# Fused cross-attention and expert feed-forward: operand rows on other partitions, padded small matmuls, written-out turns, and some transfers on GpSimd's queue

**Profile.** The page is one execution under the profiler, slowest core; times in us unless marked ns, Lnnn a source line. Parts: engine busy times, 40 slices in busy tenths (PEclk is TensorE's granted clock), DMA queues, the critical chain, the costliest instruction groups (busy, mean ns, idle before and its releaser), DMA issues.

```text
span 250.0 us, 5494 instructions
## 1 busy us (share of the span) xinstructions
PE 206.2 (82%) x1610; PEld 135.1 (54%) x1610; DVE 171.8 (69%) x456; ACT 148.1 (59%) x277; POOL 92.5 (37%) x171
## 2 busy tenths in 40 slices
PE   0630887868969998899699699888989999999993
PEld 0310565535646675576466477454656666666661
DVE  6465898628759887789659678336967596767762
ACT  7445055636547583585465476875767866656560
POOL 7259507925337455356426446642102000000000
PEclk9999999979999997999979999999999999999999
DMA  3296533561541362643633620000000010010011
GB/s 100 70 321 101 91 60 34 72 76 35 80 72 41 78 79 41 80 65 45 78 53 43 64 53 5 28 4 23 3 3 1 0 42 1 3 42 0 5 37 42
DMA packets 23732, 12.93 MB, mean 52 GB/s; under 512 B 4696, under 2 KB 23400, under 8 KB 23712
## 3 DMA queue, kind: packets, MB, share of 16 engines
q1 hardware_dynamic: 23616, 12.65, 29.6%
q0 software_dynamic: 96, 0.03, 0.1%
HBM read 3.86 MB, written 1.05 MB: 20 GB/s over the span
## 4 chain that ended last, share of the span: by engine, by line
PE 48%; DMA 17%; SPq 15%; DVE 7%; issue 7%; ACT 4%; POOL 0%; DVEq 0%; POOLq 0%
DMA sb_qk_op<-sb_qk 13%; SPq L335 11%; PE psum L862 5%; PE psum L854 4%; PE psum L944 4%; PE psum L926 3%; PE psum L905 3%; PE psum L865 3%; PE psum L863 3%; PE psum L846 3%; PE psum L848 3%; PE psum L847 3%; PE psum L902 2%; DMA sb_x<-in_x 2%; DMA sb_den<-sb_o_raw 2%
## 5 line engine op out<-in xcount | busy, mean ns | idle before, releaser
L755 DVE TENSOR_REDUCE sb_mx<-psum 128x2 f32<-128x512 f32 (+1 forms) x96 | 63.4, 680 | 25.7 <-PE psum L905 14.5
L565 ACT ACTIVATE sb_probs<-psum 128x512 f32<-128x512 f32 x96 | 55.8, 607 | 35.6 <-PE psum L926 34.4
L420 POOL TENSOR_SCALAR_AFFINE_SELECT sb_probs<-sb_probs 128x256 f32<-128x256 f32 (+1 forms) x96 | 45.4, 486 | 55.9 <-ACT sb_probs L565 55.4
L902 PE MATMUL psum<-sb_fut,sb_id_b 128*128 128x256 bf16 x64 | 18.5, 289 | 21.5 <-DMA sb_qk_op<-sb_qk 12.2
L509 ACT ACTIVATE sb_probs<-psum 128x512 f32<-128x512 f32 x36 | 21.4, 598 | 19.3 <-PE psum L848 18.8
L644 DVE TENSOR_TENSOR sb_probs<-sb_probs,psum 128x512 f32<-128x512 f32 x32 | 21.9, 683 | 15.8 <-ACT sb_probs L509 15.2
L905 PE MATMUL psum<-sb_qk_op 96*128 96x256 bf16 x128 | 26.0, 286 | 0.0
L926 PE MATMUL psum<-sb_qk_op 128*128 128x256 bf16 x128 | 24.9, 277 | 0.9 <-ACT sb_probs L565 0.7
L651 DVE TENSOR_TENSOR sb_hid_l<-sb_probs,sb_hid_h 128x512 fp32r<-128x512 f32 x36 | 24.7, 686 | 0.3
L515 ACT CAST sb_hid_h<-sb_probs 128x512 fp32r<-128x512 f32 x36 | 22.2, 616 | 2.0 <-DVE sb_probs L644 2.0
L944 PE MATMUL psum<-sb_probs,sb_v_op 128*32 128x256 f32 x256 | 21.8, 413 | 0.8 <-ACT sb_o_raw L540 0.8
(11 more groups left out here) (108 smaller groups left out, 398.9 us busy)
## 6 DMA issues: line engine op xcount, KB each, us to landing
sb_qk_op<-sb_qk SPq DMA_DIRECT2D x96, 64.0 KB
sb_ctx<-in_ctx_t SPq DMA_DIRECT2D x8, 128.0 KB, 3.6
sb_num<-sb_o_raw SPq DMA_DIRECT2D x8, 128.0 KB, 2.4
out<-sb_o_raw SPq DMA_DIRECT2D x4, 256.0 KB, 2.3
sb_x<-in_x SPq DMA_DIRECT2D x3, 256.0 KB, 5.9
sb_probs<-in_rup_t SPq DMA_DIRECT2D x1, 512.0 KB, 5.7
sb_probs<-in_rdown SPq DMA_DIRECT2D x1, 512.0 KB, 7.0
sb_x<-in_x SPq DMA_DIRECT2D x2, 128.0 KB, 2.4
```

Of the source, the lines that this page charges most:

```text
L420: nc.gpsimd.affine_select(out=v, in_=v, compare_op=ALU.is_ge, fill=0.0, base=0, pattern=[[0, v.shape[1]], [1, P]], channel_multiplier=-1). ...
L565: nc.scalar.activation(probs[g][:, u * BANK:(u + 1) * BANK], psum[:, BANK_S + n % SB, :], ACT.Exp, scale=float(DH) ** -0.5).then_inc(s_exp, 1)
L755: nc.vector.tensor_reduce(dst, src, AX, ALU.max).then_inc(m_max, 1)
L902: mm(v[:, :, P:2 * P], id_b[:, :], fut[:, :].unsqueeze(1).to_broadcast([P, 2, P]), start=True, stop=False, skip_group_check=True)
```

**Starting point.**

| what | value |
|---|---|
| time, median of 3 runs | 258.5 us (252.24 to 263.88) |
| profiled execution: time, span | 251.99 us, 250.0 us |
| busy PE / DVE / ACT / POOL | 206.2 / 171.8 / 148.1 / 92.5 us |
| from 110 to 130 us: PE / DVE / ACT / POOL busy | 17.60 / 14.56 / 11.55 / 9.38 us |
| from 190 to 210 us: PE / DVE / ACT busy | 20.00 / 14.12 / 15.34 us |
| chain that ended last, share of operand transfers (landing, issue) | 13%, 11% |
| feed-forward chunk, ACT: GELU, rounding (mean) | 598, 616 ns |
| feed-forward chunk, DVE: gating, remainder (mean) | 683, 686 ns |
| numerators `num`<-`o_raw`, 128 KB, issue to landing | 2.4 us |
| GpSimd's transfers `qk_op`<-`ones_b`, 16 KB, issue to landing | 4.4 us |

**Reference program.**

```python
x = x + xattn(layernorm(x), ctx, ctx, Wq, Wk, Wv, Wo, bq, bk, bv, bo)   # 16 heads, causal softmax
x = x + ffn(layernorm(x), ...)

def ffn(x, ...):
    shared = einsum('tse,she->th', gelu(einsum('th,seh->tse', xt, shared_up)), shared_down)
    probs = softmax(xt @ router_w.T);  topk_p, topk_i = top_k(probs, 4)
    gate = zeros_like(probs).at[rows, topk_i].add(topk_p)
    act = gelu(einsum('th,reh->tre', xt, routed_up)) * gate[:, :, None]
    return shared + einsum('tre,rhe->th', act, routed_down)
```

**Modification.** The eight rows of each pair no longer lie on neighbouring partitions of `qk_op` but four apart, over rows 0 to 31 or 64 to 95; the rows between stay zero. From the third batch on, two of the six transfers for each half are issued by GpSimd instead of SyncE. The gate product goes from 32 to 128 contraction rows, the reciprocals' product from 16 to 128, and the transposes of maxima and gates from 16 and 32 to 128 columns, with zeros in the added part; GpSimd writes these zeros at the start. The loop over turns 4 to 7 is written out. Most of the semaphore increments that stood between a wait and its instruction (`apart`) are dropped.

```diff
+    SP_PAIRS = 4
+    pair_rows = [slice(64 * (n % 2) + n // 2, 64 * (n % 2) + n // 2 + 4 * DH, 4) for n in range(len(PAIRS))]
...
-        spr = sb("spr", [2 * NR, (NCH - 1) * P], F32R)
-        hrow = sb("hrow", [H, P], F32)
+        spr = sb("spr", [P, (NCH - 1) * P], F32R)
+        hrow = sb("hrow", [P, P], F32)
...
-        m_parts = [sb(f"m_parts{h}", [P, QB, MROWS, H // 2], BF16) for h in range(2)]
+        m_parts = [sb(f"m_parts{h}", [P, QB, 2 * P // H, H // 2], BF16) for h in range(2)]
...
-        rden_h = sb("rden_h", [H, S], F32)
+        rden_h = sb("rden_h", [P, S], F32)
...
-        g_parts = sb("g_parts", [P, QB, 2, NR], F32R)
-        gate_t = sb("gate_t", [2 * NR, T], F32R)
+        g_parts = sb("g_parts", [P, QB, P // NR, NR], F32R)
+        gate_t = sb("gate_t", [P, T], F32R)
...
-            for i in range(LAST_LAG):
-                turn_of(Turn(i, i, NB))
-            with eng.Fori(0, (NB - LAST_LAG) // 2) as k:
-                for u in range(2):
-                    turn_of(Turn(k * 2 + (LAST_LAG + u), LAST_LAG + u, NB))
-            for i in range(NB, NB + LAST_LAG):
+            for i in range(NB + LAST_LAG):
                 turn_of(Turn(i, i, NB))
...
-                for n, (a, b) in enumerate(PAIRS):
-                    sp.dma_start(qk_op[side][DH * n:DH * n + DH, heads, :, :], qk[rows, a:b + 1:b - a, :]).then_inc(op_in[half], 16)
+                for n, (a, b) in enumerate(PAIRS[:SP_PAIRS] if c >= 2 else PAIRS):
+                    sp.dma_start(qk_op[side][pair_rows[n], heads, :, :], qk[rows, a:b + 1:b - a, :]).then_inc(op_in[half], 16)
...
+            nc.gpsimd.memset(rden_h[:, :], 0.0).then_inc(pads_set, 1)
+            for half in range(2):
+                nc.gpsimd.memset(m_parts[half][:, :, MROWS:, :].bitcast(F32), 0.0).then_inc(pads_set, 1)
+            nc.gpsimd.memset(hrow[:, :], 0.0).then_inc(hrow_zero, 1)
...
+            def operands(c, side, half):
+                heads = slice(half * H // 2, (half + 1) * H // 2)
+                rows = slice(half * P // 2, (half + 1) * P // 2)
+                pool.wait_ge(qk_lo, c + 1)
+                pool.wait_ge(s_ps, UNITS * (c - 2) + UNITS // 2 * (half + 1))
+                for n in range(SP_PAIRS, len(PAIRS)):
+                    a, b = PAIRS[n]
+                    pool.dma_start(qk_op[side][pair_rows[n], heads, :, :], qk2[side][rows, a:b + 1:b - a, :])\
+                        .then_inc(op_in_g[half], 16)
...
                 for t in range(UNITS):
+                    c = turn.batch(0)
+                    if t == 6 and c is not None and c >= 2:
+                        operands(c, turn.side(0), 0)
+                    c = turn.batch(1)
+                    if t == 0 and c is not None and c >= 2:
+                        operands(c, turn.side(1), 1)
...
-                        nc.scalar.copy(gate_t[:, bass.ds(c * S, S)], psum[0:2 * NR, BANK_A, 0:S])\
+                        nc.scalar.copy(gate_t[:, bass.ds(c * S, S)], psum[:, BANK_A, 0:S])\
...
                     pe.wait_ge(hid_done, count(at - 1) if isinstance(at, int) else at - 1)
-                    apart(pe)
+                    if not isinstance(at, int):
+                        apart(pe)
                     mm(psum[:, 3 + k % 2, :], spr[:, P * (k - 1):P * k], gate_t[:, cols], start=True, stop=True).then_inc(gate_ps, 1)
...
                 if t % 6 == 0:
-                    pe.wait_ge(op_in[t // 6], count(96 * (c + 1)))
+                    pe.wait_ge(op_in[t // 6], sp_pairs(c + 1))
+                    pe.wait_ge(op_in_g[t // 6], pool_pairs(c + 1))
...
-                    last = nc.tensor.transpose(bank[0:MROWS * H // 2, P * a:P * a + P],
+                    last = nc.tensor.transpose(bank[:, P * a:P * a + P],
                                                m_parts[half][:, a, :, :].rearrange("p m h -> p (m h)"), id_b[:, :])
```

More of the change, by code:

```diff
@@ L74, in xattn_moe_kernel, with sp_pairs, pool_pairs @@
     MROWS, MROW0 = 2, 96
+    SP_PAIRS = 4
+    def sp_pairs(batches):
+        return 16 * (6 * min(batches, 2) + SP_PAIRS * max(batches - 2, 0))
+    def pool_pairs(batches):
+        return 16 * (6 - SP_PAIRS) * max(batches - 2, 0)
+    pair_rows = [slice(64 * (n % 2) + n // 2, 64 * (n % 2) + n // 2 + 4 * DH, 4) for n in range(len(PAIRS))]
     VW = 32
@@ L198, in xattn_moe_kernel @@
         op_in = [sem(f"op_in{h}") for h in range(2)]
+        op_in_g = [sem(f"op_in_g{h}") for h in range(2)]
         v_ps, v_read = sem("v_ps"), sem("v_read")
@@ L209, in xattn_moe_kernel @@
         r_ps, r_exp, r_step = sem("r_ps"), sem("r_exp"), sem("r_step")
-        g_step, g_last = sem("g_step"), sem("g_last")
+        g_step, g_last, g_zero, pads_set, spr_zero, hrow_zero = (sem("g_step"), sem("g_last"), sem("g_zero"), sem("pads_set"),
+                                                                   sem("spr_zero"), sem("hrow_zero"))
         gt_ps, gt_read = sem("gt_ps"), sem("gt_read")
@@ L330, in operands @@
                     sp.wait_ge(m_ps, UNITS // 2 * half + 1)
-                apart(sp)
                 sp.wait_ge(s_ps, count(UNITS * (c - 2) + UNITS // 2 * (half + 1)))
                 qk = qk2[side]
-                for n, (a, b) in enumerate(PAIRS):
-                    sp.dma_start(qk_op[side][DH * n:DH * n + DH, heads, :, :], qk[rows, a:b + 1:b - a, :]).then_inc(op_in[half], 16)
+                for n, (a, b) in enumerate(PAIRS[:SP_PAIRS] if c >= 2 else PAIRS):
+                    sp.dma_start(qk_op[side][pair_rows[n], heads, :, :], qk[rows, a:b + 1:b - a, :]).then_inc(op_in[half], 16)
             def maxima(c, side, half):
@@ L351, in turn_of @@
                     load_ctx(1, 1, ctx1_in)
+                    sp.wait_ge(hrow_zero, 1)
                     for dst, src in ((id_b, ident_bf), (fut, future), (wv_sb, wv_t), (bv_sb, bv), (wo_sb, wo_t),
-                                     (rw_sb, router_t), (hrow, head_rows), (exno, expert_no.partition_broadcast(P)),
+                                     (rw_sb, router_t), (hrow[0:H, :], head_rows), (exno, expert_no.partition_broadcast(P)),
                                      (bo_sb, bo.partition_broadcast(P))):
@@ L377, in turn_of @@
                     sp.wait_ge(rden_ps, count(c))
-                    sp.dma_start(rden_h[:, :], rden[:, :]).then_inc(rden_in, 16)
+                    sp.dma_start(rden_h[0:H, :], rden[:, :]).then_inc(rden_in, 16)
                 c = turn.batch(0)
@@ L414, in select @@
                 pool.wait_ge(s_exp, count(UNITS * c + t + 1))
-                apart(pool)
                 if u < 2:
@@ L477, in turn_of @@
                         pool.dma_start(k_op[side][MROW0:MROW0 + MROWS, :, :], ones_b[:, :]).then_inc(ones_in, 16)
+                    nc.gpsimd.memset(g_parts[:, :, 2:, :].bitcast(F32), 0.0).then_inc(g_zero, 1)
                     pool.wait_ge(w_hi, 1)
@@ L488, in _ @@
             rstd_1(1)
+            nc.gpsimd.memset(spr[:, :].bitcast(F32), 0.0).then_inc(spr_zero, 1)
             attention(pool, turn_of)
@@ L551, in project @@
                 for half in range(2):
-                    act.wait_ge(op_in[half], count(96 * (c - 1)))
+                    act.wait_ge(op_in[half], sp_pairs(c - 1) if c > 0 else 0)
+                    act.wait_ge(op_in_g[half], pool_pairs(c - 1))
                 if isinstance(c, int) and c == 0:
@@ L616, in turn_of @@
                     nc.scalar.copy(dn_h[:, :], dn_f).then_inc(w_hi, 1)
-                    nc.scalar.copy(spr[:, :], spr_b[0:2 * NR, :, :].rearrange("p c e -> p (c e)")).then_inc(spr_set, 1)
+                    act.wait_ge(spr_zero, 1)
+                    nc.scalar.copy(spr[0:2 * NR, :], spr_b[0:2 * NR, :, :].rearrange("p c e -> p (c e)")).then_inc(spr_set, 1)
                 if turn.at == 1:
@@ L702, in choose @@
                     dve.wait_ge(r_ps, count(c + 1))
-                    apart(dve)
                     for a in range(QB):
@@ L952, in transpose_maxima @@
                 pe.wait_ge(m_split, count(4 * c + 2 * half + 2))
+                if c == 0:
+                    pe.wait_ge(pads_set, 3)
                 wait_bank(turn, BANK_B, f"max{half}")
-                apart(pe)
                 bank = psum[:, BANK_B, :].bitcast(BF16)
                 for a in range(QB):
-                    last = nc.tensor.transpose(bank[0:MROWS * H // 2, P * a:P * a + P],
+                    last = nc.tensor.transpose(bank[:, P * a:P * a + P],
                                                m_parts[half][:, a, :, :].rearrange("p m h -> p (m h)"), id_b[:, :])
@@ L1028, in turn_of @@
                     if t == 11 and c is not None:
+                        pe.wait_ge(g_zero, 1)
                         pe.wait_ge(g_last, count(c + 1))
                         wait_bank(turn, BANK_A, "gates")
-                        apart(pe)
                         for a in range(QB):
-                            last = nc.tensor.transpose(psum[0:2 * NR, BANK_A, P * a:P * a + P],
```

(1 more changed line is left out.)

**Outcome.** The kernel now needs 8.9% less time.

The changed kernel takes 230.39 us (median of 10 runs, 227.6 to 231.57) beside 254.31 us before (10 runs, 251.2 to 263.88): 0.911 of the time before, 95% interval 0.906 to 0.916. The profiled execution of the changed kernel took 231.19 us with a span of 229.4 us, 20.6 us less than the span before. Two marks on TensorE say where: the first gate product and the first matmul of the feed-forward loop (chunk 19 of 36).

What follows compares the result with a forecast made beforehand. TensorE was taken to set the pace of both attention and feed-forward. Gains of 13 + 2 + 10 less 1 us make 24 us, so 258.5 becomes about 235 us, range 224 to 247, with 0.89 for faster.

Steps and rivals of the forecast that it cites:

- the eight neighbouring partitions: Attention operand transfers: the last lands 5.56 us after issue; a transfer twice the size, spread over many partitions, takes 2.4 us.
- The gain a turn: Attention: TensorE's 1.98 us wait for the next batch's operands mostly goes, about 1.9 us in some seven turns, 13 us.
- the 5.56 us: Attention: time given from the end of issue to the last of six operand transfers landing, at 122.71 us.
- Two of six transfers on GpSimd: Attention: four SyncE issues plus spreading end about 4 us earlier; GpSimd's two, 1 us each plus about 4.4 us landing, just in time.
- the fast case of that step: Attention: GpSimd writes its two operand transfers in an estimated 1 us each, so they land just in time.
- such a hold-up of VectorE: Attention: GpSimd's late masks and variance steps hold up VectorE; 4 us more a turn, ending near 264 us; 0.05 for slower.
- slow writing: Attention, strongest way to the other side: GpSimd takes say 4 us per transfer, operands land later than now, near 264 us.
- The padding in the feed-forward part: Gate product padded from 32 to 128 rows: up to 0.40 us back per chunk; 0.3 us taken in 32 chunks, 10 us.
- the 12 us of its two terms: Padding in both stages: 10 us for the feed-forward gate product and 2 us for the attention turns.
- The padding in the turns: Attention: padding the small transposes and the 16-row product may give 0.3 us a turn, 2 us.
- The written-out turns: Attention turns written out run the same work; nothing counted.
- GpSimd's longer start: Kernel start: a few clears on GpSimd cost perhaps 1 us.

**Why the prediction was right in its sum and wrong in some of its terms.**

The prediction was 235 us, from 24 us of gain on a time before of 258.5 us; measured were 230.39 us and a gain of 23.9 us on 254.31 us. The sum agrees by luck, because terms that were too small and terms that were too large cancelled.

**Main cause: the operands land sooner, because their rows are spread.** The prediction named the eight neighbouring partitions as what makes the operand transfers slow. That held. With the rows spread and nothing else changed, the kernel before went from 255.3 to 237.3 us, 0.935 of its time; with the rows put back and everything else kept, the changed kernel went from 230.4 to 249.9 us, from 0.911 to 0.984 of the time before. GpSimd's 64 KB transfers land in 2.6 us with spread rows and in 5.4 us with neighbouring ones. The Trainium skill, page "SBUF — State Buffer", section "Door 1: The DMA port swizzle", says that transfers reach SBUF through 16 ports and that which port a partition uses goes by bits 2 to 4 and bit 6 of its number. By that rule eight neighbouring partitions from a multiple of eight touch two ports, and eight partitions four apart within 32 touch eight. The trace agrees as to the order, 5.4 against 2.6 us; that the ports are the reason is not shown, as no run used another spacing.

**The gain a turn was sized too low: 1.9 us predicted, 2.6 us measured.** The prediction counted only the time that TensorE stands still before the first operands, and took the 1.98 us of one turn for every turn. Over three turns the rows four apart, alone, saved 7.8 us: 4.0 us less standing still, which is 1.3 us a turn, and 3.8 us because the same 500 matmuls took less time, at a granted clock of 1.00 instead of 0.94. Behind one wait of 2 us in the kernel before, the granted clock was 0.67 over the next 4.2 us, so part of that stretch ran at the lower of its two levels (1.2 and 2.4 GHz); behind another of 1.9 us it stayed at 1.00. So the wait was sized too high, and the slower matmuls that followed some of the waits were left out. The prediction also counts the 5.56 us until the last operands land from the end of their issue; in the trace that issue runs from 117.15 to 117.77 us, so the 5.56 us start with it, and 4.94 us are left behind its end. No term of the sum hangs on this.

**Two of six transfers on GpSimd: counted as part of the gain, they cost 5.8 us.** The prediction took four issues instead of six as part of what brings the operands in time, and GpSimd's part as just in time. The operands were in time, but that did not need the split: with all six on SyncE and rows spread, TensorE waited 0.2 us in all for them, and the kernel took 224.6 us against 230.4 us (by the ratios, 0.884 and 0.911, some 7 us). GpSimd wrote its transfers quickly (0.69 us each, below the 1 us estimated), so the fast case of that step came true; what was missed is that they shift GpSimd's other work, so that in the third turn a small VectorE instruction began inside one of GpSimd's additions and was held up for 3.83 us (0.41 us with all six on SyncE). TensorE then waited 2.48 us and ran on at a granted clock of 0.50 to the end of that turn. With GpSimd's transfers kept back until the fifth batch, the third turn fell from 17.7 to 13.7 us and the kernel to 227.3 us. The prediction did name such a hold-up of VectorE, but only for the case of slow writing of 4 us each, and at 4 us in every turn. Of the rest, 2.6 us by the medians, about 1.2 us stand in the turn in which GpSimd's transfers then start and the two behind it; the remainder is not settled.

**The padding in the feed-forward part: right mechanism, too many chunks.** The prediction took 0.3 us in each of 32 chunks, 10 us. In the loop, where TensorE is busy all the time, a chunk fell from 2.01 to 1.63 us, nearly the full 0.4 us, and the loop lost 5.5 us over its 16 chunks with a gate product. The other 16 are mixed into the last turns, and there only 0.7 us came of it in the profiled execution, 6.2 us in all. In that stretch TensorE is not what ends last; the timeline of the changed kernel shows it waiting for VectorE in the middle of it, and its clock falling behind the wait:

```profile
170.65 0.72 PE L1053 MATMUL psum<-sb_wo,sb_att 128*128 128x128 f32 x4 [2.19 <-DVE sb_att L814]
```

```profile
164.60:171.40 6.80, 4.61 (x23) 3.60 (x22) 5.06 (x18) 5.31 (x8) 0.46 (x2) 0.98 0.01 3
171.40:175.00 3.60, 3.60 (x11) 2.87 (x10) 2.75 (x9) 1.48 (x3) 0.95 (x2) 0.56 0.00 0
```

From 164.60 us TensorE is busy for 4.61 of 6.80 us, and in the 3.60 us after that its granted clock is 0.56, so that matmuls follow each other every 0.43 us instead of every 0.23 us. The wait and the fall of the clock are two things. The kernel in which GpSimd's transfers start only with the fifth batch, otherwise the same, waits 2.17 us at the same place, and there the clock stayed at 1.00:

```profile
160.07:166.87 6.80, 4.63 (x24) 3.63 (x23) 5.09 (x18) 5.28 (x8) 0.46 (x2) 1.00 0.02 3
166.87:170.47 3.60, 3.60 (x18) 2.93 (x17) 3.57 (x11) 2.46 (x5) 0.95 (x2) 1.00 0.00 0
```

In that execution the mixed stretch took 35.5 us, 2.3 us less than the 37.8 us before, while TensorE's busy time in it fell by 5.5 us, from 36.05 to 30.54 us: over half of what the padding saved there was waited away. The slower clock took another 1.6 us in the changed kernel's profiled execution; why it fell in one and not in the other is not shown. So the term came to 6.2 or 7.8 us, not 10. The step that failed is to count a stage's saving for chunks that run in another stage. That a change of shape costs time by itself held: undoing all of the padding, and nothing else, cost 8.0 us, and the gate product's weight load then stood still in 31 of 32 chunks. With all six transfers on SyncE the padding was worth 11.0 us by the medians, nearly the 12 us of its two terms. The Trainium skill, page "TensorEngine Tiling (Array Packing)", section "Key Properties", states that changing the tiling mode drains TensorE; the trace agrees, with steps of 0.32, 0.43 and 0.34 us around the 32-row product where 128-row ones follow each other every 0.23 us.

**The padding in the turns** was put at 0.3 us a turn; undoing it cost 0.27 us a turn with the split and 0.47 us without it. **The written-out turns** were counted as nothing; together with the dropped increments 0.26 us a turn was seen beside spread rows, and in whole times it was too small to show. **GpSimd's longer start** was counted as 1 us lost. TensorE's third projection came 1.2 us later (38.26 against 37.06 us), but the clears are not shown to be the cause: with the rows spread and no clears at all it came at 39.35 us.

**What to carry to other kernels.**

Read a transfer's landing against its size and against the partitions that it writes: one that takes longer than a larger one may be slow for where it writes, and a stride in the row numbers can cure it without touching the work; here it was worth some 16 to 18 us. A saving counts only in the stage in which its engine ends last, so place every instance of it on the timeline before multiplying; and where TensorE has to wait, look at the granted clock behind the wait as well, in more than one execution, since it fell behind some waits of about 2 us and not behind others. Before work is handed to an engine with a low busy share, try the change without that part: here the receiving engine's share was 37%, and most of the price that could be placed came from one instruction of another engine, held up for 3.8 us in a single turn.

**What the runs showed of the hardware that was not expected.**

VectorE instructions that copy or scale within SBUF could last until the end of a run of GpSimd instructions, not just of one. In the changed kernel four such instructions took 8.22 us together, and one of them 6.6 us, until 28.11 us; GpSimd worked without a pause until 28.03 us. Their row on VectorE and the last row on GpSimd:

```profile
19.89 8.22 DVE L712 TENSOR_SCALAR sb_xn<-sb_x,sb_mv,sb_rs 128x128 f32<-128x128 f32 x4
```

```profile
25.42 2.61 POOL L420 TENSOR_TENSOR sb_dn_l<-sb_probs,sb_dn_h 128x1152 fp32r<-128x1152 f32 x1
```

In the kernel before the same four took 1.95 us and were done (22.01 us) before GpSimd began its first long subtraction:

```profile
20.06 1.95 DVE L682 TENSOR_SCALAR sb_xn<-sb_x,sb_mv,sb_rs 128x128 f32<-128x128 f32 x4
```

```profile
22.97 2.61 POOL L409 TENSOR_TENSOR sb_up_l<-sb_probs,sb_up_h 128x1152 fp32r<-128x1152 f32 x1 [0.18 <-ACT sb_up_h L615]
```

That order is no explanation: in both kernels the last of the four began 0.32 us after a transfer issue of GpSimd had begun (at 21.68 us before, at 21.51 us after), and it took 0.33 us in one and 6.6 us in the other. What decides it is not shown.

The Trainium skill, page "SBUF — State Buffer", section "Who interferes with whom", says that VectorE's two-port modes and GpSimd share a pair of ports, and that the one that comes second is blocked for the whole instruction of the other. The trace agrees in many places: a split that began at 77.23 us, inside a mask of GpSimd, ended at 77.78 us, 0.03 us after the mask. It differs in the third turn, where the hold-up lasted over several instructions of GpSimd in a row, 3.83 us against 1.35 us for the longest single one of them. GpSimd's working without a pause did not suffice for that: with its transfers kept back until the fifth batch it worked from 43.84 to 52.24 us without one, and the same split, begun with a mask at 48.95 us, took 0.41 us.
